# An eight-stage transformer chain in float32: another order of the transposes, the turns of x and context, and the evictions in its attention groups

### What does this kernel compute?

```python
x = L0(x, ctx)   # self attention, cross attention, gated feed-forward
x = L1(x, ctx)   # cross attention, 8 heads of 256, then a normalisation
x = L2(x, ctx)   # cross attention
x = L3(x, ctx)   # self attention, cross attention, gated feed-forward

def attention(h, ctx):                      # five times, 16 heads of 64
    q, k, v = h @ Wq, ctx @ Wk, ctx @ Wv
    p = softmax(q @ k.T * scale)            # per head
    return (p @ v) @ Wo + bo + x            # h = layernorm(x); self: ctx = h
```

### What was edited?

On TensorE the transposes of the first half's quads 0 to 3 now stand in one run ahead of the pieces of projection 0 to 3, those of the second half in two runs of two quads among the pieces 4 to 9. The tail of a group has the order M0, X0, X1, C0, C1, M1 (M0, X0, X1, M1 where the prepared group needs no context) in place of X0, M0, X1, C0, M1, C1 (X0, M0, X1, M1). ScalarE computes the exponentials of quads 4 to 7 with nothing between, and those of the next group's quads 2 and 3 ahead of all turns. The eviction of the third q piece goes from ScalarE to VectorE, and VectorE's evictions of q and v stand earlier among its drains; this is done once per attention group that projects. Reciprocals and the rounding of weight chunks are placed to suit.

```diff
 def tail_order(nxt):
-    return ["X0", "M0", "X1", "C0", "M1", "C1"] if KIND[nxt[0]] == CROSS else ["X0", "M0", "X1", "M1"]
+    return ["M0", "X0", "X1", "C0", "C1", "M1"] if KIND[nxt[0]] == CROSS else ["M0", "X0", "X1", "M1"]
 # ScalarE, attention
-                exps(ph, g, 4, psS[0])
-                exps(ph, g, 5, psS[1])
-                if proj:
-                    drain_q(proj[0], 2, ub + 4)
-                exps(ph, g, 6, psS[2])
-                exps(ph, g, 7, psS[3])
+                for i in range(4, 8):
+                    exps(ph, g, i, psS[i % 4])
...
                     drain_v(proj[0], 1, ub + 11)
+                    exps(*proj, 2, psS[2])
+                    exps(*proj, 3, psS[3])
                 order = tail_order(nxt)
                 for use, k in zip(order, ring_places(order)):
...
-                    if use == "X0":
-                        if proj:
-                            exps(*proj, 2, psS[2])
...
-                    if use == "X1":
-                        if proj:
-                            exps(*proj, 3, psS[3])
...
 # VectorE, attention
                 reciprocals(ph, g, 4)
+                if proj:
+                    drain_q(proj[0], 2, ub + 4)
                 reciprocals(ph, g, 5)
                 if proj:
                     drain_k(2, ub + 5)
+                    drain_q(proj[0], 3, ub + 6)
                 drain_turned(ph, g, 4)
                 reciprocals(ph, g, 6)
-                if proj:
-                    drain_q(proj[0], 3, ub + 6)
                 drain_turned(ph, g, 5)
                 reciprocals(ph, g, 7)
-                drain_turned(ph, g, 6)
                 if proj:
                     drain_v(proj[0], 0, ub + 8)
+                drain_turned(ph, g, 6)
                 drain_turned(ph, g, 7)
...
                     score_maxima(*proj, 3)
+                    for i in range(3):
+                        reciprocals(*proj, i)
...
-                    if use in ("X0", "X1") and proj:
-                        for i in range(2):
-                            reciprocals(*proj, 2 * b + i)
-                    if use == "M0" and left == 1:
...
+                    if use == "M0":
+                        if proj:
+                            reciprocals(*proj, 3)
...
 # TensorE, attention
-                turn_probabilities(ph, g, 0)
-                turn_probabilities(ph, g, 1)
+                for i in range(4):
+                    turn_probabilities(ph, g, i)
                 if proj:
                     pe.wait_ge(g_drained[1], hb - (KIND[proj[0]] == CROSS))
-                piece(0)
-                turn_probabilities(ph, g, 2)
-                piece(1)
-                turn_probabilities(ph, g, 3)
-                piece(2)
-                piece(3)
+                for k in range(4):
+                    piece(k)
                 weigh(0)
                 weigh(1)
                 scores(ph, g, 1)
-                piece(4)
-                for i in range(4, 8):
-                    piece(i + 1)
-                    turn_probabilities(ph, g, i)
+                for k in (4, 5, 6):
+                    piece(k)
+                turn_probabilities(ph, g, 4)
+                turn_probabilities(ph, g, 5)
+                piece(7)
+                piece(8)
+                turn_probabilities(ph, g, 6)
+                turn_probabilities(ph, g, 7)
                 piece(9)
                 weigh(2)
                 weigh(3)
```

More of the change, by code:

```diff
@@ L685, in attention @@
                     act.wait_ge(g_full, ub + 8)
-                    round_chunk(ph + 1, 0)
-                    round_chunk(ph + 1, 1)
+                    for c in range(3):
+                        round_chunk(ph + 1, c)
                 round_o(ph, g, 2)
@@ L698, in attention @@
                         turn(nxt[0], int(use[1]), ub + p0 + k, k % 2)
-                    if use == "X0":
-                        if proj:
-                            exps(*proj, 2, psS[2])
-                        if left == 1:
-                            round_chunk(ph + 1, 2)
-                    if use == "X1":
-                        if proj:
-                            exps(*proj, 3, psS[3])
-                        if left == 1:
-                            round_chunk(ph + 1, 3)
+                if left == 1:
+                    round_chunk(ph + 1, 3)
             def mlp(ph, g, left):
@@ L1068, in attention @@
                         turn(*nxt, b, ub + p0 + k, k % 2)
-                    if use in ("X0", "X1") and proj:
-                        for i in range(2):
-                            reciprocals(*proj, 2 * b + i)
-                    if use == "M0" and left == 1:
-                        dve.wait_ge(wa_split, wa_due(ph + 1, 2))
-                        low_chunk(ph + 1, 2)
+                    if use == "M0":
+                        if proj:
+                            reciprocals(*proj, 3)
+                        if left == 1:
+                            dve.wait_ge(wa_split, wa_due(ph + 1, 2))
+                            low_chunk(ph + 1, 2)
                     if use == "M1" and left == 1:
```

### What does the profiler show before the change?

One profiled execution on the slowest core, in us unless ns is written; L12 is line 12 of the kernel. 1 busy time (PEld: TensorE's weight loads), 2 busy tenths in 40 slices (PEclk: granted clock), 3 DMA queues, 4 the chain that ended last, 5 costly groups with the idle time before them and its releaser, 6 DMA issues. The chain is left out here.

```text
span 2133.6 us, 49248 instructions
## 1 busy us (share of the span) xinstructions
PE 2029.3 (95%) x17632; PEld 1866.4 (87%) x17632; DVE 1357.8 (64%) x3638; ACT 1140.6 (53%) x4102; POOL 621.1 (29%) x577
## 2 busy tenths in 40 slices
PE   6999989999989999999978999989999899998999
PEld 5899988999889977888867999989999889997999
DVE  5666666767656633445366766776666676766665
ACT  4555565565644434535345555655555656565344
POOL 2322242332434400101022322432222432224343
PEclk9999999999989999999998999999999999999999
DMA  4200001000040020000002000011000020000000
GB/s 142 85 0 0 0 6 65 11 5 10 1 130 13 1 79 6 11 10 5 11 6 84 11 10 5 1 40 46 0 0 0 6 70 6 10 5 2 10 16 15
DMA packets 37107, 49.93 MB, mean 23 GB/s; under 512 B 10369, under 2 KB 31873, under 8 KB 35713
## 3 DMA queue, kind: packets, MB, share of 16 engines
q1 hardware_dynamic: 36562, 47.20, 7.0%
q10 hardware_dynamic: 432, 1.21, 0.1%
HBM read 46.31 MB, written 2.10 MB: 23 GB/s over the span
## 5 line engine op out<-in xcount | busy, mean ns | idle before, releaser
L510 POOL TENSOR_TENSOR Pr<-Pr,rsum 128x512 f32<-128x512 f32 x352 | 371.4, 1064 | 1239.1 <-DVE rsum L956 1239.0
L610 ACT ACTIVATE Pr<-psS,negmax 128x128 f32<-128x128 f32 x1408 | 499.3, 397 | 143.4 <-DVE negmax L947 143.3
L1279 PE MATMUL psG<-hTh,WAh 128*128 128x256 f32 x1088 | 334.3, 307 | 10.7 <-DVE hTl L915 4.1
L610 ACT ACTIVATION_READ_ACCUMULATOR Pr<-psS,negmax 128x1 f32 x1408 | 334.6, 238 | 0.0
L1280 PE MATMUL psG<-hTl,WAh 128*128 128x256 f32 x1088 | 314.1, 289 | 0.0
L1281 PE MATMUL psG<-hTh,WAl 128*128 128x256 f32 x1088 | 314.1, 289 | 0.0
L1317 PE MATMUL psS<-ident,Pr 128*128 128x128 f32 x1408 | 220.5, 286 | 48.3 <-POOL Pr L510 48.2
L1279 PE MATMUL psO<-WBh,Oh 128*128 128x256 f32 x896 | 261.3, 292 | 0.6 <-DVE Ol L965 0.6
L1281 PE MATMUL psO<-WBh,Ol 128*128 128x256 f32 x896 | 253.6, 283 | 0.0
L1280 PE MATMUL psO<-WBl,Oh 128*128 128x256 f32 x896 | 253.5, 283 | 0.0
L961 DVE COPY big<-psS 128x512 f32<-128x512 f32 x320 | 216.2, 686 | 52.1 <-PE psS L1317 49.8
(11 more groups left out here) (171 smaller groups left out, 4572.1 us busy)
## 6 DMA issues: line engine op xcount, KB each, us to landing
cRaw<-in_ctx SPq DMA_DIRECT2D x32, 192.0 KB, 2.4
raw<-in_L_xattn_Wq SPq DMA_DIRECT2D x3, 1024.0 KB, 5.0
raw<-in_L_xattn_Wo SPq DMA_DIRECT2D x3, 1024.0 KB, 11.6
raw<-in_L_xattn_a_Wq SPq DMA_DIRECT2D x2, 1024.0 KB, 5.4
raw<-in_L_xattn_a_Wo SPq DMA_DIRECT2D x2, 1024.0 KB, 14.1
cRaw<-in_ctx SPq DMA_DIRECT2D x32, 64.0 KB, 2.2
raw<-in_L_xattn_ff_Wp SPq DMA_DIRECT2D x1, 2048.0 KB, 8.2
raw<-in_L_xattn_Wq SPq DMA_DIRECT2D x1, 2048.0 KB, 7.3
```

Of the source, the lines that this page charges most:

```text
L510: pool.tensor_tensor(p4, p4, rsum[:, i % 4, :].unsqueeze(2).to_broadcast([P, 4, P]), ALU.mult).then_inc(p_ready, 1)
L610: ins = act.activation(Pr[:, i % 4, h * P:(h + 1) * P], scores[:, h * P:(h + 1) * P], ACT.Exp, bias=negmax[:, i % 4, h:h + 1], accum_out=e ...
L1279: pe.matmul(ps, lh, rh, start=start, stop=False)
```

### How long did it take before?

| | |
|---|---|
| time, median of 3 | 2132.12 us (2130.78 to 2132.26) |
| profiled execution, time and span | 2135.43 us, 2133.6 us |
| TensorE matmul busy | 2029.3 us (95%), 17632 instructions |
| VectorE busy | 1357.8 us (64%) |
| ScalarE busy | 1140.6 us (53%) |
| GpSimd busy | 621.1 us (29%) |
| mean granted TensorE clock | 0.976 |

### What happened to the run time?

Slower: a run takes 4.6% more time than it did.

The changed kernel takes 2230.82 us (median, 2229.92 to 2231.90) against 2132.19 us for the kernel before: a ratio of 1.0464, 95% interval [1.0446, 1.0482], which is 98.6 us slower. The forecast was 2188 us, with 2148 to 2215 us as its range: the direction was right, and the time lies outside the range.

What follows compares the result with a forecast made beforehand. TensorE, busy 95% of the span, was taken to bound the kernel. 2132 us plus 70 of waits plus 13 of slower clock minus 23 of gain gave 2192 us, lowered to 2188 us, range 2148 to 2215 us.

Steps and rivals of the forecast that it cites:

- this wait: Tails of 22 groups: c0 waits about 2.3 us, c1 another 0.9 us, for the drains of x; 70 us.
- the clock behind the gaps: TensorE slower after idle gaps in the tails: some 1.2 us lost in about half of the 22 groups, 13 us.
- The gain, put at 23 us: TensorE's waits for probabilities, 48.2 us over 43 waits, shrink in part: 20 to 25 us gained, slower clock behind some included.
- fewer runs of transposes save nothing by themselves: TensorE's transposes: 0.11 us for each further one, eight 1.03 us, four 0.60 us, so no fixed price per run to save.
- A final lowering by 4 us: Sum of 2192 us lowered slightly to 2188 us, since the order of the drains may overlap more than assumed.
- The other way that the prediction named: Turns' drains hide almost wholly, VectorE and ScalarE reaching them early: 2110 us; chance of faster 0.12.

### Why the prediction had the direction right and the size wrong

- **The main cause: the transposes (turns) of x and of the context stand together between the two merges.** The two turns of the context, c0 and c1, reuse the banks of the two turns of x, x0 and x1, and these are free again only when ScalarE and then VectorE have drained x. In the changed kernel nothing of TensorE covers that drain: c0 waits 2.40 us and c1 0.41 us in one tail of a group, and all waits of this kind grew from 3.4 us to 72.0 us. With the second merge alone moved between the turns of x and those of the context the kernel took 2136.9 us in place of 2230.8 us. The prediction had this wait: 3.2 us in each of 22 groups, 70 us in all, where the trace has 68.6 us more. The Trainium skill, "Perfetto Trace Analysis", § Matmuls, says that independent groups of matmuls should rotate through different PSUM banks so that one group's evacuation overlaps the matmuls of the next. The trace agrees: two banks and no other work give 2.40 us of idleness.
- **Two moves share this cause, and either one is enough.** The prediction named both, the order of the tail and the exponentials of quads 2 and 3 ahead of the drains, but took them for one wait and did not say that each brings it alone. With the order alone put back the kernel still took 2216.3 us, because ScalarE drained x0 only behind the exponentials, after the merge meant to cover it. With the order alone changed in the kernel before it took 2303.9 us. With both put back it took 2122.7 us, so the tail costs 108.1 us.
- **The step that failed: the clock behind the gaps, sized at 13 us.** The prediction took 1.2 us of loss in about half of the 22 groups, from a row of four slow transposes behind one gap. Measured, the second merge behind the gap is slow in all 22: it takes 3.85 to 5.27 us, 4.54 us on average, instead of 2.95 us, which is 1.6 us each and 35 us in all. In one tail the granted clock is 0.50, the lower of the levels of 1.2 and 2.4 GHz, from 418.30 to 425.00. With the gap filled by 24 unneeded matmuls per group of this kind c0 and c1 came no sooner behind x0 (3.01 and 4.11 us in one tail, against 3.00 and 4.10 us without the filling), and the kernel took 2191.5 us, 39.3 us less, at a mean clock of 0.981 instead of 0.957. That is three times the term, and with it the sum would have been 2132 + 70 + 39 - 23 = 2218 us, outside the range. The Trainium skill, "TensorE: Matmul & The Clock Gate", § What's actually happening, says that the throttled clock is the default and activity releases it. By that rule a filled gap keeps the clock up, and the trace agrees, with 1.00 in the stretches behind one filled gap and a merge of 2.94 to 2.97 us in 21 of 22 tails.
- **The gain, put at 23 us, was too high.** The waits for probabilities fell from 48.2 to 19.3 us, by 28.9 us, which is more than assumed, but 14.9 us of new waits for the q pieces that VectorE evicts and 6.9 us more for turned probabilities came in. With the order of the tail and the place of its exponentials put back, the rest of the change saved 11.5 us (ratio 0.9948 [0.9932, 0.9965]). That the third q piece went to VectorE was no loss: given back to ScalarE, the changed kernel took 32.1 us more.
- **Right, as far as rows show it: fewer runs of transposes save nothing by themselves.** Sixteen transposes in one run last 1.91 us and eight last 1.04 us, again 0.11 us for each further one. No run changed the grouping alone.
- **The range was too narrow.** A final lowering by 4 us, for drains that might overlap more than assumed, had no row behind it, and the top of 2215 us left no room for a slow merge behind every gap. The other way that the prediction named, drains that hide almost wholly and a time of 2110 us, did not come: TensorE waited 72.0 us for them.

With the measured terms the sum closes: 2132.2 + 68.6 + 39.3 - 11.5 = 2228.6 us, against 2230.8 us. The split between clock and idleness is good to a few microseconds, since the slow merges alone add up to 35 us and TensorE's idle time grew by 60.4 us.

### What carries over to other kernels?

Before small transposes are put together, ask when their bank is drained: the work that stands between two users of one bank is what hides the drain, and it must stand behind the moment when the draining engine gets to it, not only behind the transpose. Price an idle gap of TensorE with what runs behind it as well: here 2.8 us of idleness in one tail brought 2.3 us of slower matmuls (5.26 us for a merge in place of 2.96 us), and 1.6 us on average over 22 tails. When each of two moves alone delays the same resource, undoing one of them shows almost nothing; undo both before clearing either.

### What did the runs show of the hardware that was not expected?

- Gaps of 2.40 and 0.41 us with only turns next to them were followed by 6.7 us at granted clock 0.50, which covered the whole merge. A single gap of 2.41 us, in the kernel with the order of the tail alone put back, was followed by a slow merge as well (4.38 us there, 4.05 to 4.47 us over all 22 tails), while gaps of 0.42 to 0.50 us left it at the full clock. Extra matmuls with unused results in the place of the gaps made the kernel 39.3 us faster.
- Going from matmuls to transposes and back has no fixed price to be seen: runs of 4, 8 and 16 transposes last 0.60, 1.03 to 1.04 and 1.91 us, at the same 0.11 us for each further one. The first matmul behind a run is 0.08 us longer from start to start (0.20 in place of 0.12 us), but the run of four takes only 0.36 us from its start to that matmul, 0.08 us less than 4 x 0.11 us.
